# A graph-attention kernel with layer norm: the last half tile normalised by GpSimd and stored from ScalarE's queue

### What does this kernel compute?

```python
q, k, v = heads(x @ Wq + bq), heads(x @ Wk + bk), heads(x @ Wv + bv)
scores = einsum('bhqd,bhkd->bhqk', q, k) / sqrt(32)
scores = where(adj[:, None] == 0, -inf, scores)
attn = softmax(scores, axis=-1)
y = x + einsum('bhqk,bhkd->bhqd', attn, v).transpose(0, 2, 1, 3).reshape(b, 64, 512) @ Wo + bo
out = (y - mean(y)) / sqrt(var(y) + 1e-5)
```

### Which lines change?

The second half of the last pair is normalised on GpSimd, right after GpSimd's own rstd, and stored by a DMA that ScalarE issues. VectorE keeps the first half and SyncE its store. The wait of SyncE at the end, for nine stores, is as before.

```diff
+        last_part_normed = sem("last_part_normed")
@@ block.sync
             def store(p):
-                for i, cols in enumerate(out_parts(p)):
-                    if p < LAST:
-                        sp.wait_ge(normed, p + 1)
-                    else:
-                        sp.wait_ge(last_normed, i + 1)
-                    sp.dma_start(out_v[p * P:(p + 1) * P, cols], resid[:, p, cols]).then_inc(stored, 16)
+                if p < LAST:
+                    sp.wait_ge(normed, p + 1)
+                else:
+                    sp.wait_ge(last_normed, 1)
+                cols = out_parts(p)[0]
+                sp.dma_start(out_v[p * P:(p + 1) * P, cols], resid[:, p, cols]).then_inc(stored, 16)
@@ block.gpsimd, inverse_deviation(p)
                 nc.gpsimd.tensor_tensor(rstd[:, p:p + 1], var_eps[:, p:p + 1], minus_half[:],
                                         ALU.pow).then_inc(rstd_ready, 1)
+                if p == LAST:
+                    cols = out_parts(LAST)[1]
+                    pool.wait_ge(rstd_ready, PAIRS)
+                    nc.gpsimd.tensor_scalar(resid[:, LAST, cols], resid[:, LAST, cols], mean_var[:, 0:1],
+                                            rstd[:, LAST:], ALU.subtract, ALU.mult).then_inc(last_part_normed, 1)
@@ block.scalar, called last
+            def store_last_part():
+                cols = out_parts(LAST)[1]
+                act.wait_ge(last_part_normed, 1)
+                act.dma_start(out_v[LAST * P:, cols], resid[:, LAST, cols]).then_inc(stored, 16)
@@ block.vector
             def normalise_last():
                 dve.wait_ge(rstd_ready, PAIRS)
-                for cols in out_parts(LAST):
-                    nc.vector.tensor_scalar(resid[:, LAST, cols], resid[:, LAST, cols], mean_var[:, 0:1],
-                                            rstd[:, LAST:], ALU.subtract, ALU.mult).then_inc(last_normed, 1)
+                cols = out_parts(LAST)[0]
+                nc.vector.tensor_scalar(resid[:, LAST, cols], resid[:, LAST, cols], mean_var[:, 0:1],
+                                        rstd[:, LAST:], ALU.subtract, ALU.mult).then_inc(last_normed, 1)
```

More of the change, by code:

```diff
@@ L541, in _ @@
             normalise(6)
+            store_last_part()
         @block.vector
```

### What did one profiled run look like?

One profiled execution on the slowest core, in us unless ns is written; L12 is line 12 of the kernel. 1 busy time (PEld: TensorE's weight loads), 2 busy tenths in 40 slices (PEclk: granted clock), 3 DMA queues, 4 the chain that ended last, 5 costly groups with the idle time before them and its releaser, 6 DMA issues.

```text
span 116.9 us, 3327 instructions; the slowest of 8 cores (115.3 to 116.9 us)
## 1 busy us (share of the span) xinstructions
PE 110.2 (94%) x1442; PEld 87.8 (75%) x1442; DVE 73.6 (63%) x103; ACT 57.7 (49%) x88; POOL 52.8 (45%) x61
## 2 busy tenths in 40 slices
PE   7899999999999999999999999999999999999910
PEld 2499887888877888787887788787878878778910
DVE  0426680397538949481985999899898974233551
ACT  4434665998622452536335038533396269334520
POOL 0350000000199999915561391954819972403240
PEclk9999999999999999999999999999999999999998
DMA  2989999998960000123002101104221204540213
GB/s 63 244 237 313 300 295 365 269 231 186 296 257 8 0 0 0 36 61 88 6 0 53 48 6 45 51 0 133 52 50 46 93 19 129 165 147 0 90 48 132
DMA packets 8862, 13.32 MB, mean 114 GB/s; under 512 B 1296, under 2 KB 3600, under 8 KB 8848
## 3 DMA queue, kind: packets, MB, share of 16 engines
q1 hardware_dynamic: 8560, 12.85, 38.1%
q10 hardware_dynamic: 288, 0.27, 0.8%
HBM read 8.92 MB, written 2.10 MB: 94 GB/s over the span
## 4 chain that ended last, share of the span: by engine, by line
PE 89%; DMA 3%; issue 2%; ACT 1%; POOL 1%; POOLq 1%; DVE 0%; DVEq 0%
PE ps_rest L729 14%; PE ps_rest L730 12%; PE ps_rest L731 12%; PE ps_rest L858 6%; PE ps_s L823 6%; PE ps_rest L859 6%; PE ps_rest L862 5%; PE ps_rest L840 5%; PE ps_s L729 3%; PE ps_s L731 3%; PE ps_s L730 3%; DMA x_raw<-in_xT 3%; PE ps_rest L760 2%; PE ps_rest L764 2%; PE ps_rest L768 2%
## 5 line engine op out<-in xcount | busy, mean ns | idle before, releaser
L325 POOL TENSOR_TENSOR resid<-resid,bo_rows 128x512 f32<-128x512 f32 x8 | 10.1, 1288 | 24.2 <-DMA resid<-in_x 24.2
L858 PE MATMUL ps_rest<-wo_hi,oT_hi 128*128 128x512 f32 (+1 forms) x36 | 13.5, 383 | 0.0
L859 PE MATMUL ps_rest<-wo_lo,oT_hi 128*128 128x512 f32 (+1 forms) x36 | 13.0, 368 | 0.0
L729 PE MATMUL ps_rest<-wv_hi,x_hi 128*128 128x512 f32 x32 | 12.8, 400 | 0.0
L730 PE MATMUL ps_rest<-wv_lo,x_hi 128*128 128x512 f32 x32 | 12.5, 390 | 0.0
L731 PE MATMUL ps_rest<-wv_hi,x_lo 128*128 128x512 f32 x32 | 12.5, 389 | 0.0
L446 ACT COPY w_stage<-w_stage 128x1024 f32<-128x1024 f32 x8 | 8.4, 1046 | 7.1 <-DVE w_stage L608 7.1
L316 POOL TENSOR_TENSOR x_raw<-x_raw,row_inv 128x1024 f32<-128x1024 f32 x5 | 9.5, 1906 | 5.2 <-DVE row_inv L599 5.2
L309 POOL TENSOR_TENSOR x_raw<-x_raw,row_max 128x1024 f32<-128x1024 f32 x5 | 9.5, 1905 | 4.3 <-DVE row_max L593 4.3
L452 ACT CAST oT_hi<-ps_rest 128x512 fp32r<-128x512 f32 x8 | 4.7, 588 | 12.2 <-PE ps_rest L840 12.1
L428 ACT ACTIVATE qT<-ps_rest,biases 128x512 f32<-128x512 f32 x8 | 5.3, 691 | 9.7 <-PE ps_rest L731 8.4
(11 more groups left out here) (87 smaller groups left out, 266.1 us busy)
## 6 DMA issues: line engine op xcount, KB each, us to landing
resid<-in_x SPq DMA_DIRECT2D x4, 512.0 KB, 13.8
w_stage<-w_stage SPq DMA_DIRECT2D x32, 64.0 KB, 2.0
x_raw<-in_xT SPq DMA_DIRECT2D x7, 256.0 KB, 7.9
out<-resid SPq DMA_DIRECT2D x7, 256.0 KB, 2.1
w_stage<-in_Wk SPq DMA_DIRECT2D x4, 256.0 KB, 8.9
w_stage<-in_Wv SPq DMA_DIRECT2D x4, 256.0 KB, 7.0
x_raw<-in_Wo SPq DMA_DIRECT2D x4, 256.0 KB, 8.0
w_stage<-in_Wq SPq DMA_DIRECT2D x3, 256.0 KB, 7.4
```

Of the source, the lines that this page charges most:

```text
L325: nc.gpsimd.tensor_tensor(resid[:, p, :], resid[:, p, :], bo_rows[:], ALU.add).then_inc(resid_biased, 1)
L729: nc.tensor.matmul(dst, l_hi, r_hi, start=c == 0, stop=False)
L858: nc.tensor.matmul(bank, hi[:, c], w_hi["o"][:, c, cols], start=c == 0, stop=False)
L859: nc.tensor.matmul(bank, hi[:, c], w_lo["o"][:, c, cols], start=False, stop=False)
```

### How fast was the old version?

| what | value |
|---|---|
| time, median of 3 runs | 118.52 us (118.46 to 120.21) |
| the profiled execution, its own time | 118.43 us |
| its span, first to last instruction, slowest core | 116.9 us (cores 115.3 to 116.9) |
| TensorE busy | 110.2 us, 94% of the span |
| VectorE / ScalarE / GpSimd busy | 73.6 / 57.7 / 52.8 us |
| granted TensorE clock, by core | 0.989 to 0.997 |

### Did it help?

Run time went up by 0.51%.

| | before | after |
|---|---|---|
| median of all 21 runs | 118.58 us | 119.37 us |
| median of the runs compared | 118.52 us | 119.03 us |
| ratio of the runs compared, 95% interval | | 1.0051 (1.0030 to 1.0072) |
| profiled execution, its own time | 118.43 us | 119.21 us |
| its span, slowest core | 116.9 us (core 7) | 117.5 us (core 5) |

The change made the kernel slower by half a per cent, about 0.6 us by the ratio. In some executions a few cores show a granted clock near 0.82 and take some 13 us longer; such executions, and such cores in the traces of the experiments, are left out of every comparison.

What follows compares the result with a forecast made beforehand. The prediction took the serial tail after the last matmul as the bound: the last issue 0.06 us later, landing unchanged at 1.8 us and the rest unchanged sum to +0.06 us, so 118.6 us, range 118.2 to 119.1.

Steps and rivals of the forecast that it cites:

- The tail as the bound: After the last matmul: rstd, normalisation, store and landing run serially with nothing else, so every 0.1 us counts fully.
- GpSimd's half tile at 0.75 us: GpSimd's normalisation of the second half: half of 1097 ns plus about 0.2 us fixed, estimated at 0.75 us.
- the 0.09 us foreseen: Between GpSimd's own rstd and its normalisation: a gap of some 0.09 us, as for the earlier pairs.
- The stores: Last store from ScalarE: its issue no longer than SyncE's, begun 0.06 us later, and landing still 1.8 us.
- saved by not queueing two halves: On the tail: the saving from not queueing two halves and two issues is spent on slower GpSimd; sum +0.06 us.
- The number of its slower side: GpSimd's half waits for VectorE's 0.41 us or its two-pointer form costs 1.2 us: 119.0 us, still within 2%.

### Why the prediction missed

**The tail as the bound: right.** The prediction said that nothing hides the last normalisation and store, so that each 0.1 us counts. Every experiment bore it out: the last issue at 1.37, 1.71, 1.77, 2.07 and 2.46 us after rstd's start gave an end at 3.53, 3.73, 3.90, 4.25 and 4.59 us.

**GpSimd's half tile at 0.75 us: wrong, and this is the step that failed.** It took 1.36 us. GpSimd began it 0.12 us after its own rstd, near the 0.09 us foreseen; the duration was the miss. The estimate halved GpSimd's 1097 ns for a one-input selection on 128x512 and added 0.2 us, as if a tile's cost went by its inputs and columns. The runs show otherwise. With GpSimd waiting until VectorE was done it still took 1.24 us, so at most 0.12 us is contention; with one step in place of two it took 1.07 us; with 128 columns in place of 256 it took 1.01 us. A line through the two widths gives 2.8 ns per column and 0.65 us that doesn't go by columns, beside VectorE; the second step is 0.29 us of the 1.36. The 776 ns of a two-input subtraction at the very same width gave a false sense of a bound: this operation with one tensor input and two pointer operands is slower than that one with two tensor inputs. The 1097 ns was itself untypical: it was read on core 7, and on the other seven cores of the same execution that instruction took 0.63 to 0.64 us, from which the same working gives 0.52 us, further off still.

The Trainium skill, "GPSIMD Engine Reference", section 3.1, measures about 2.6 cycles at 1.2 GHz per element for a two-input operation, an estimate of 2.2 ns per column. This case's two-input rows agree with it (1.29 us on 128x512 and mostly 0.73 us on 128x256, 2.2 ns per column); the two-pointer normalisation lies above it at 2.8, and its 0.65 us beside the columns carries nearly as much of the cost as the columns do.

**The main cause of the outcome** is therefore GpSimd's 1.36 us, which puts the last store's issue 2.07 us after rstd's start where VectorE's 0.74 us for both halves allow 1.37. With GpSimd normalising and both stores on SyncE's queue as of old, the stretch from the start of rstd to the end was 4.40 us against 3.88. That figure rests on the traces of four cores, which lie within 0.1 us of one another.

**The stores: half right.** The prediction had ScalarE's issue no longer than SyncE's and the landing unchanged at 1.8 us; the issue took 0.35 us against 0.43, though SyncE's takes 0.33 us when it isn't right behind another, and the landing 1.80 us against 1.85. What it left out is that moving the last store earns time. With the store alone moved the stretch was 3.53 us against 3.88. About 0.1 us of the gain is an earlier and shorter issue, and 0.24 us is a shorter close of the program (0.36 us against 0.60 from SyncE's branch to the end), where SyncE waited 0.2 us for TensorE's sequencer in place of 0.4 us for its own. The close followed the queue in every kernel: 0.60 us in both with the last store on SyncE, 0.36 us in all six traces with it on ScalarE. By time that run's ratio was 0.9985 (0.9928 to 1.0042), so the gain is shown by the trace and not by the clock. Together: 0.72 us lost to GpSimd (3.53 to 4.25 us, both with the store on ScalarE), 0.35 us earned by the queue, 0.37 us lost on the tail, and 0.5% in the measured ratio, 1.0051 (1.0030 to 1.0072). The two do not simply add: with both stores on SyncE GpSimd costs 0.52 us, and with GpSimd normalising the queue earns 0.15.

**What "saved by not queueing two halves" was worth: almost nothing.** VectorE's two halves overlap into 0.74 us, and SyncE was free for the second issue as the second half came ready. The split over two engines could save at most VectorE's 0.33 us for its second half. VectorE is done 1.34 us after rstd's start and GpSimd begins 0.68 us after it, so GpSimd would have to finish in under 0.66 us to gain anything; it took 1.36 us, and even on 128 columns 1.0 us.

**The number of its slower side came true, in part by luck.** "Its two-pointer form costs 1.2 us, and the time is 119.0 us" was given as the strongest way to be slower, and the median of the runs compared was 119.03 us. The operation cost 1.24 us alone but 1.36 us in the change itself, which by the prediction's own sum, with the end moved by as much as the last issue, makes about 119.2 us; that the tail grew by 0.37 us only is owed to the queue, whose gain the prediction left out. What was wrong is that a slow operation was taken for the unlikely case, when no row bounded a two-pointer operation at that width and the likeliest value was borrowed from another form.

What stays open is why the closing wait of SyncE is on itself and longer after it issued the last store (only seen, in the kernel before and in the run with both stores on SyncE), how much of the 0.12 us is contention, and what the 0.65 us is. No run has the two widths without VectorE beside it. The operation also runs only once in an execution, so a cost of its first use isn't ruled out: on core 7 of the kernel before, the first of three like GpSimd subtractions on 128x1024 took 2.36 us and the other two 1.91. Against a chance delay of that kind speaks that the 1.36 us came out the same on all eight cores.

### What carries over to other kernels?

On a serial tail, work split off to a slower engine pays only if that engine, its fixed time included, is done before the fast engine would have been; take its cost from a row of the same form (steps, pointer operands, width), read on several cores, and where there is none, treat the price as unknown and not as the nearest row's. A store or another issue can be worth moving to an idle engine's queue by itself: here the queue gave 0.35 us back and the split computation cost twice that. Test the two halves of such a change apart.

### What did the runs show of the hardware?

- GpSimd's tensor_scalar with two pointer operands: 1.00 to 1.01 us on 128x128 and 1.36 us on 128x256 beside VectorE, 1.24 us on 128x256 with VectorE idle; 1.07 us on 128x256 with one step, beside VectorE. VectorE: 0.48 us on 128x384 and 0.41 us on 128x256.
- The same GpSimd instruction can differ by 0.45 us between cores of one execution: a one-input selection on 128x512 took 1.10 us on one core and 0.63 to 0.64 us on the other seven.
- Two such VectorE operations in a row took 0.74 us and not 0.82: the second adds only 0.33 us.
- A DMA issue of SyncE's right behind another took 0.43 us against 0.33 us for one that it had waited for; ScalarE's took 0.35 us.
- From SyncE's branch behind the last landing to the end of the span it was 0.60 us where SyncE had issued the last store and 0.36 us where ScalarE had.
